# A two-layer expert kernel: its opening rewritten over two DMA queues, GpSimd and PSUM

### What does this kernel compute?

```python
# layer 0: adapter, per batch row b; x is [2, 2048, 512] float32
hidden = gelu(x @ down_W.T + down_b)                      # 128 wide
out    = hidden @ expert_W[idx].T + expert_b[idx]         # where the id is valid, else hidden
hidden = out + domain_emb[idx]
x1     = layernorm(hidden @ up_W.T + up_b + x, 1e-5) * ln_gamma + ln_beta
# layer 1: expert feed-forward, one of 8 experts per batch row
h = gelu(x1 @ Wi[e] + bi[e])                              # 2048 wide
y = layernorm(h @ Wo[e] + bo[e] + x1, 1e-12) * gamma[e] + beta[e]
```

### Which lines change?

SyncE's queue keeps the ids, up_W, the expert's matrix, the token rows and the weights; down_W and the four input chunks are issued by ScalarE on its own queue, ahead of its first activation. `ids_all` is loaded second instead of fourth, and the `valid` flags (L634 to L637) are computed ahead of the split of down_W. SyncE reads one expert number before it issues the expert's load. `up_bias`'s input and the feed-forward vectors are issued later, the first weight chunk earlier, and bi has a semaphore of its own.

GpSimd builds `exp_w` of batch 0, with a wait after each step; VectorE takes the rest of up_W from GpSimd and keeps the bias (`expert_bias`). The adapter's sum and layer norm stay in the PSUM bank up to the last step, which writes `rows` (all tiles). The bias product for `up_b` moves behind the early products, `up_bias(0)` behind the first four `h_rest`, and GpSimd's wait for it into tile 0. `inverse_root` of blocks 2 and 3 moves ahead of `wi_rest` 2 and 3. `WARM` changes.

```diff
 UP_AT, NORM_AT, TURN_AT, SPLIT_AT = (4, 6, 8, 10), (5, 7, 9, 11), (6, 8, 10, 12), (7, 9, 11, 13)
-WARM = (11, 1, 7, 8)
+WARM = (14, 1, 12, 6)
...
         sp.dma_start(ids[:, 0:2, :], ids_d.rearrange("p (i b) -> p i b", b=BATCH)).then_inc(ids_landed, 16)
-        sp.dma_start(down_raw[:, :], down_d).then_inc(down_landed, 16)
-        for k in range(KD):
-            sp.dma_start(xt_raw[:, k, :], xT_d[0, :, k, :]).then_inc(xt_first[k], 16)
-            if k == 0:
-                sp.dma_start(ids_all[:, :], ids_d[:, 0:BATCH].to_broadcast([P, BATCH])).then_inc(ids_all_landed, 16)
+        sp.dma_start(ids_all[:, :], ids_d[:, 0:BATCH].to_broadcast([P, BATCH])).then_inc(ids_all_landed, 16)
...
         sp.dma_start(up_raw, upW_d).then_inc(up_landed, 16)
-        sp.dma_start(up_b[:, 1:2, :], vec0_d[:, 0:1, :].to_broadcast([P, 1, D])).then_inc(up_b_landed, 16)
...
         sp.wait_ge(idx_ready, 2)
-        e0 = [sp.value_load(idx[0:1, 0, b:b + 1], min_val=0, max_val=E0 - 1) for b in range(BATCH)]
+        def load_exp(b):
+            e = sp.value_load(idx[0:1, 0, b:b + 1], min_val=0, max_val=E0 - 1)
+            sp.dma_start(exp_raw[:, b, :], exp_d[e, :, :]).then_inc(exp_landed[b], 16)
+        load_exp(0)
+        for s in range(SUB):
+            sp.dma_start(rows[:, 0, s, :], x_d[0, s, :, :]).then_inc(rows_landed[s], 16)
+            if s == 0:
+                sp.dma_start(up_b[:, 1:2, :], vec0_d[:, 0:1, :].to_broadcast([P, 1, D])).then_inc(up_b_landed, 16)
...
         def load_ffn(b):
-            sp.dma_start(bi[:, b, :], bi_d[e1[b], :, :]).then_inc(ffn_landed[b], 16)
+            sp.dma_start(bi[:, b, :], bi_d[e1[b], :, :]).then_inc(bi_landed[b], 16)
-        sp.dma_start(exp_raw[:, 0, :], exp_d[e0[0], :, :]).then_inc(exp_landed[0], 16)
-        for s in range(SUB):
-            sp.dma_start(rows[:, 0, s, :], x_d[0, s, :, :]).then_inc(rows_landed[s], 16)
+        load_w(0, 0)
...
         sp.dma_start(vec0[:, :, :], vec0_d[:, 1:3, :].to_broadcast([P, 2, D])).then_inc(vec0_landed, 16)
-        load_w(0, 0)
...
         load_w(0, 1)
-        load_ffn(0)
...
         load_w(0, 3)
-        sp.dma_start(exp_raw[:, 1, :], exp_d[e0[1], :, :]).then_inc(exp_landed[1], 16)
+        load_ffn(0)
+        load_exp(1)
...
             load_w(0, c)
+        sp.wait_ge(up_w_ready, 1)
...
+        steps = [0]
+        def step(ins):
+            steps[0] += 1
+            ins.then_inc(pool_step, 1)
+            pool.wait_ge(pool_step, steps[0])
...
                            down_w[:, 0, :, :].bitcast(F32), ALU.subtract).then_inc(down_w_ready, 1)
-        pool.wait_ge(up_w_hi, 1)
-        pool.tensor_tensor(up_w[:, 1, :], up_raw, up_w[:, 0, :].bitcast(F32), ALU.subtract).then_inc(up_w_ready, 1)
+        pool.wait_ge(valid_ready, 1)
+        pool.wait_ge(down_w_ready, 1)
+        step(pool.tensor_scalar(exp_off[:, :], ident[:, :], valid[:, 1, 0:1], None, ALU.mult))
+        pool.wait_ge(exp_landed[0], 16)
+        w = exp_raw[:, 0, 0:A]
+        step(pool.tensor_scalar(w, w, valid[:, 0, 0:1], None, ALU.mult))
+        step(pool.tensor_tensor(w, w, exp_off[:, :], ALU.add))
+        step(pool.tensor_copy(exp_w[:, 0, :], w))
+        pool.tensor_tensor(exp_w[:, 1, :], w, exp_w[:, 0, :].bitcast(F32), ALU.subtract).then_inc(exp_w_ready, 1)
...
         pool.wait_ge(up_b_landed, 16)
...
         wi_rest(0, 1)
+        inverse_root(0, 0, 2)
+        inverse_root(0, 0, 3)
...
         wi_rest(0, 3)
-        inverse_root(0, 0, 2)
-        inverse_root(0, 0, 3)
...
         wo_rest(0, 1)
-        pool.wait_ge(up_b_ready, 1)
-        pool.wait_ge(ffn_landed[0], 32)
+        pool.wait_ge(ffn_landed[0], 16)
...
                     wo_rest(*ahead(t, bt, bu, c + WO_AHEAD)[::2])
+                if c == 3 and isinstance(t, int) and t == 0:
+                    pool.wait_ge(up_b_ready, 1)
...
+        act.dma_start(down_raw[:, :], down_d).then_inc(down_landed, 16)
+        for k in range(KD):
+            act.dma_start(xt_raw[:, k, :], xT_d[0, :, k, :]).then_inc(xt_first[k], 16)
...
-        def normalize(blk, t, subs, row, gamma, beta, eps, done):
+        def normalize(blk, t, subs, part, row, gamma, beta, eps, done):
...
                 dve.wait_ge(sum_ready[blk], SUB * t + s + 1)
-                dve.bn_stats(stats[blk][:, s, :], row(s)).then_inc(stats_ready[blk], 1)
+                dve.bn_stats(stats[blk][:, s, :], part(s)).then_inc(stats_ready[blk], 1)
...
             for s in subs:
-                dve.scalar_tensor_tensor(out=row(s), in0=row(s), scalar=mv[blk][:, s, 0:1], in1=gamma,
+                dve.scalar_tensor_tensor(out=part(s), in0=part(s), scalar=mv[blk][:, s, 0:1], in1=gamma,
...
                 dve.wait_ge(rstd_ready[blk], SUB * t + s + 1)
-                dve.scalar_tensor_tensor(out=row(s), in0=row(s), scalar=rstd[blk][:, s:s + 1], in1=beta,
+                dve.scalar_tensor_tensor(out=row(s), in0=part(s), scalar=rstd[blk][:, s:s + 1], in1=beta,
...
             dve.wait_ge(xb_ready, SUB * u + s + 1)
-            dve.tensor_tensor(r, bank, r, ALU.add).then_inc(sum_ready[0], 1)
-        def adapter_rows(u, subs, parity):
-            normalize(0, u, subs, lambda s: rows[:, parity, s, :], g0, be0, EPS0, x1_ready)
+            dve.tensor_tensor(bank, bank, r, ALU.add).then_inc(sum_ready[0], 1)
+        def adapter_rows(u, subs, parity, bank):
+            normalize(0, u, subs, bank, lambda s: rows[:, parity, s, :], g0, be0, EPS0, x1_ready)
...
-            dve.wait_ge(down_w_ready, 1)
...
             dve.tensor_tensor(exp_w[:, 1, :], w, exp_w[:, 0, :].bitcast(F32), ALU.subtract).then_inc(exp_w_ready, 1)
+        def expert_bias(b):
+            dve.wait_ge(exp_landed[b], 16)
...
+        dve.wait_ge(ids_all_landed, 16)
+        step(dve.tensor_scalar(valid[:, 0, :], ids_all[:, :], 0.0, None, ALU.is_ge))
+        step(dve.tensor_scalar(valid[:, 1, :], ids_all[:, :], float(E0), None, ALU.is_lt))
+        step(dve.tensor_tensor(valid[:, 0, :], valid[:, 0, :], valid[:, 1, :], ALU.mult))
+        dve.tensor_scalar(valid[:, 1, :], valid[:, 0, :], -1.0, 1.0, ALU.mult, ALU.add).then_inc(valid_ready, 1)
...
             xt_rest(0, k)
-            if k == 1:
-                dve.wait_ge(ids_all_landed, 16)
-                step(dve.tensor_scalar(valid[:, 0, :], ids_all[:, :], 0.0, None, ALU.is_ge))
-                step(dve.tensor_scalar(valid[:, 1, :], ids_all[:, :], float(E0), None, ALU.is_lt))
-                step(dve.tensor_tensor(valid[:, 0, :], valid[:, 0, :], valid[:, 1, :], ALU.mult))
-                step(dve.tensor_scalar(valid[:, 1, :], valid[:, 0, :], -1.0, 1.0, ALU.mult, ALU.add))
-        dve.wait_ge(const_ready, 3)
-        expert_matrix(0)
+        dve.wait_ge(up_w_hi, 1)
+        dve.tensor_tensor(up_w[:, 1, :], up_raw, up_w[:, 0, :].bitcast(F32), ALU.subtract).then_inc(up_w_ready, 1)
+        dve.wait_ge(valid_ready, 1)
+        expert_bias(0)
...
         fold_rest(0)
-        adapter_sum(0, 0, 0, acc[:, 0, :])
-        adapter_sum(0, 1, 0, acc[:, 1, :])
+        def acc_part(s):
+            return acc[:, s, :]
+        adapter_sum(0, 0, 0, acc_part(0))
+        adapter_sum(0, 1, 0, acc_part(1))
...
         dve.wait_ge(vec0_landed, 16)
-        adapter_rows(0, (0, 1), 0)
-        adapter_sum(0, 2, 0, acc[:, 2, :])
-        dve.wait_ge(up_b_landed, 16)
-        up_bias(0, ps_h[:, 0, :])
+        adapter_rows(0, (0, 1), 0, acc_part)
+        adapter_sum(0, 2, 0, acc_part(2))
...
         x1t_rest(0, 1, 0)
-        adapter_sum(0, 3, 0, acc[:, 3, :])
-        adapter_rows(0, (2, 3), 0)
+        adapter_sum(0, 3, 0, acc_part(3))
+        adapter_rows(0, (2, 3), 0, acc_part)
...
         x1t_rest(0, 3, 0)
-        dve.wait_ge(ffn_landed[0], 32)
+        dve.wait_ge(bi_landed[0], 16)
...
             h_rest(0, c)
+        up_bias(0, ps0[:, 1, :])
...
                 if c == 2 and isinstance(t, int) and t == 0:
+                    dve.wait_ge(exp_w_ready, 1)
+                    dve.wait_ge(fold_done, 1)
...
                     expert_matrix(1)
+                    expert_bias(1)
...
                 if c == 9 and isinstance(t, int) and t == 0:
-                    dve.wait_ge(ffn_landed[1], 32)
+                    dve.wait_ge(bi_landed[1], 16)
+                    for b in range(BATCH):
+                        dve.wait_ge(ffn_landed[b], 16)
...
                     adapter_sum(t + 1, s, 1 - parity, ps0[:, s % 2, :])
-                    adapter_rows(t + 1, (s,), 1 - parity)
+                    adapter_rows(t + 1, (s,), 1 - parity, lambda s: ps0[:, s % 2, :])
...
             adapter_up(0, 0, s, acc[:, s, :], alone=False)
-        bias_product(0, ps_h[:, 0, :]).then_inc(bias_done, 1)
...
         pe.wait_ge(x1t_split, 2)
-        pe.wait_ge(up_b_ready, 1)
...
             early_products(c, SUB - 1).then_inc(mm1_done, 1)
+        bias_product(0, ps0[:, 1, :]).then_inc(bias_done, 1)
...
```

(7 more changed lines are left out.)

### What does the profiler show before the change?

The page is one execution under the profiler, slowest core; times in us unless marked ns, Lnnn a source line. Parts: engine busy times, 40 slices in busy tenths (PEclk is TensorE's granted clock), DMA queues, the critical chain, the costliest instruction groups (busy, mean ns, idle before and its releaser), DMA issues.

```text
span 791.1 us, 10619 instructions
## 1 busy us (share of the span) xinstructions
PE 765.8 (97%) x3406; PEld 632.6 (80%) x3406; DVE 550.2 (70%) x1067; ACT 348.6 (44%) x602; POOL 493.3 (62%) x398
## 2 busy tenths in 40 slices
PE   5899999999999999999999999999999999999995
PEld 4788888788878888788887888878887888888884
DVE  6856894779946897468956799467994789745115
ACT  3154444534454444444445344543445434443442
POOL 4556765495656776467574867549565677656435
PEclk9899999999999999999999999999999999999998
DMA  8931000120002100027321200022000110001001
GB/s 275 411 110 51 0 1 1 71 89 1 1 0 98 64 1 0 26 94 282 103 80 66 93 0 0 0 83 77 0 0 0 53 53 0 0 14 41 0 1 53
DMA packets 17031, 45.40 MB, mean 57 GB/s; under 512 B 2274, under 2 KB 2530, under 8 KB 16098
## 3 DMA queue, kind: packets, MB, share of 16 engines
q1 hardware_dynamic: 16994, 44.99, 15.9%
HBM read 36.59 MB, written 8.39 MB: 57 GB/s over the span
## 4 chain that ended last, share of the span: by engine, by line
PE 89%; DVE 6%; issue 3%; DMA 1%; ACT 1%; POOL 1%; DVEq 0%; SPq 0%; ACTq 0%
PE acc L707 14%; PE acc L709 14%; PE acc L708 14%; PE ps_h L707 14%; PE ps_h L708 14%; PE ps_h L709 14%; PE ps L707 2%; PE ps L708 2%; PE ps L709 2%; DVE xt L504 1%; DVE rows L586 1%; DVE rows L542 1%; DMA xt_raw<-in_xT 1%; ACT ps_h L412 0%; DVE rows L536 0%
## 5 line engine op out<-in xcount | busy, mean ns | idle before, releaser
L270 POOL TENSOR_TENSOR wi<-w_raw,wi 128x512 fp32r<-128x512 f32 x128 | 166.2, 1299 | 240.9 <-ACT wi L396 240.0
L411 ACT ACTIVATE h<-ps_h,bi_now 128x512 fp32r<-128x512 f32 x126 | 86.9, 690 | 347.4 <-PE ps_h L709 347.3
L575 DVE TENSOR_TENSOR h<-ps_h,h 128x512 fp32r<-128x512 f32 x126 | 86.7, 689 | 163.9 <-ACT ps_h L412 162.9
L707 PE MATMUL acc<-wo,h 128*128 128x512 f32 x512 | 199.5, 390 | 0.0
L709 PE MATMUL acc<-wo,h 128*128 128x512 f32 x512 | 199.4, 389 | 0.0
L708 PE MATMUL acc<-wo,h 128*128 128x512 f32 x512 | 199.4, 389 | 0.0
L707 PE MATMUL ps_h<-x1t,wi 128*128 128x512 f32 (+1 forms) x512 | 197.9, 387 | 0.0
L708 PE MATMUL ps_h<-x1t,wi 128*128 128x512 f32 (+1 forms) x512 | 197.7, 386 | 0.0
L709 PE MATMUL ps_h<-x1t,wi 128*128 128x512 f32 (+1 forms) x512 | 197.6, 386 | 0.0
L276 POOL TENSOR_TENSOR wo<-w_raw,wo 128x512 fp32r<-128x512 f32 x128 | 166.4, 1300 | 7.1 <-ACT wo L402 7.1
L564 DVE STREAM_TRANSPOSE ps<-rows 32x128 f32<-32x128 f32 x448 | 144.6, 323 | 6.5
(11 more groups left out here) (123 smaller groups left out, 582.6 us busy)
## 6 DMA issues: line engine op xcount, KB each, us to landing
w_raw<-in_w SPq DMA_DIRECT2D x32, 512.0 KB, 8.7
rows<-in_x SPq DMA_DIRECT2D x32, 256.0 KB, 2.8
out<-rows SPq DMA_DIRECT2D x32, 256.0 KB, 2.0
xt_raw<-in_xT SPq DMA_DIRECT2D x7, 1024.0 KB, 4.8
vec<-in_vec SPq DMA_DIRECT2D x2, 768.0 KB, 10.7
xt_raw<-in_xT SPq DMA_DIRECT2D x4, 256.0 KB, 5.4
vec<-in_vec SPq DMA_DIRECT2D x1, 512.0 KB, 7.5
down_raw<-in_down SPq DMA_DIRECT2D x1, 256.5 KB, 2.8
```

The costliest lines, as they stand in the source:

```text
L270: pool.tensor_tensor(slot[:, 1], w_raw[:, c, 0, :].rearrange("p (k i) -> p k i", k=KD), slot[:, 0].bitcast(F32), ALU.subtract).then_inc(wi ...
L411: act.activation(h[:, c % H_RING, 0, :], bank, ACT.Gelu, bias=bias)
L575: dve.tensor_tensor(h[:, c % H_RING, 1, :], hidden_bank(t, c), h[:, c % H_RING, 0, :].bitcast(F32), ALU.subtract).then_inc(h_split, 1)
L707: pe.matmul(out, left[0], right[0], start=start, stop=False)
```

### How fast was the old version?

| what | value |
|---|---|
| device time, 3 runs | 791.4 us median (791.22 to 792.25) |
| profiled execution, first to last instruction | 791.1 us |
| mean granted TensorE clock | 0.990 of full |
| PE / PEld busy | 765.8 us (97%) / 632.6 us (80%) |
| DVE / ACT / POOL busy | 550.2 us (70%) / 348.6 us (44%) / 493.3 us (62%) |
| chain that ended last | PE 89%, DVE 6%, issue 3%, DMA 1%, ACT 1%, POOL 1% |

### Faster or slower?

Run time went down by 1.0%.

| | before | after |
|---|---|---|
| device time, median of 4 runs | 791.3 us (789.8 to 792.3) | 783.2 us (782.9 to 784.4) |
| profiled execution, span | 791.1 us | 781.5 us |
| ratio of the times, 95% interval | | 0.990 (0.9886 to 0.9913) |
| mean granted TensorE clock | 0.990 | 0.997 |

What follows compares the result with a forecast made beforehand. TensorE's own work bounds the steady part, so only the first 50 us, one chain across engines, can give time. The gain of 9.95 less 0.55 is 9.4, so 791.4 - 9.4 = 782.0 us, range 779.2 to 786.0.

Steps and rivals of the forecast that it cites:

- three signs of being wrong: Clock of 0.50 in 14 to 20, an input chunk landing after 9.1, or a new TensorE wait starting tile 1.
- First term: Opening chain up to `exp_b`: ready at 14.0 instead of 18.27, a gain of 4.3 us, between 2.4 and 6.5.
- rival C: Input loading: the two queues bring nothing earlier, 0.8 less gain, 782.8 us; chance 0.13.
- Second term: First twelve products after `exp_b`: full TensorE clock instead of half, a gain of 2.4 us, or none.
- Rival A: First twelve products: half clock stays and they cost 2.4 more, 784.4 us; chance 0.14.
- Norm in PSUM: Adapter norm, blocks 0 and 1: last steps 0.65 apart instead of 1.7, normed at 21.45 and 22.1.
- rival B: Norm's last step from PSUM still pays for GpSimd's work, 1.0 on block 1 and 0.9 later, 783.9; chance 0.08.
- Dummies: Ahead of the first transposes: 12 dummy calls of 0.244 end at 22.7, losing 1.2 us of the gain.
- Second half: Blocks 2 and 3 to the first `down_layer`: wait to 30.2 for `wi` 2, start at 39.9 against 49.85, 9.95 gained.
- Bias product: Three matmuls, 0.7 us, ahead of `down_layer(0, 0)`: the fourth product is reached later, costing 0.55 us.
- `up_bias` "fits within 0.1": Start of tile 1: `up_bias(0)` puts 0.65 us ahead of VectorE's input rests, wanted by TensorE 3.5 behind; it fits.
- Steady part: After the opening: 28 last norm steps about 1.0 us shorter on VectorE, but TensorE doesn't wait for them; nothing gained.

Runs made afterwards that it cites:

- e3: The changed kernel with the expert matrix of batch 0 on VectorE again and the rest of up_W on GpSimd; 789.4 us.
- e9: The kernel before with only the expert matrix of batch 0 on GpSimd and the rest of up_W on VectorE; 785.7 us, ratio 0.9937.
- e5: The kernel before with ten more dummy calls on TensorE ahead of the fold product; 789.7 us, ratio 0.9975.
- e6: The kernel before with only down_W and the input chunks issued by ScalarE; 791.0 us beside 792.2, ratio 0.9992.
- e10: e7 with 9 dummy calls instead of 12 ahead of the first transposes; 779.6 us, ratio to before 0.9844.
- e4: The changed kernel with the roots of blocks 2 and 3 behind the rests of `wi` 2 and 3 again; 781.2 us.
- e7: The changed kernel with the roots placed as in e4 and `up_bias(0)` behind the first two input rests of tile 1; 780.25 us.
- e1: The changed kernel with down_W and the four input chunks issued by SyncE again, behind `ids_all`; 783.85 us.
- e11: The kernel before with only the adapter's sum and norm in PSUM, expert matrix on GpSimd and rest of up_W on VectorE; 780.9 us, ratio 0.9862.

### Where the prediction was right and where wrong, step by step

The sum was 9.4; the spans differ by 9.6. The agreement is partly luck, since terms missed in opposite directions: up to the bias product all came 0.8 earlier than put (39.11, not 39.9), and tile 1 gave 0.7 back. Two of the three signs of being wrong that I had named came true, a chunk behind 9.1 and a new wait of TensorE in tile 1, while the time lay in the range.

- **First term, 4.3.** Measured 4.7. The result is near, the way to it is not. The expert's load landed at 9.5 instead of 7.0 and GpSimd's steps took 0.45 to 0.83 instead of 0.45, so `exp_w` came at 12.2 instead of 8.8 and was what the fold waited for; I had named the rest of up_W. The chunk landed at 9.27 instead of 8.3: as far as the chunks go, the mechanism of rival C, and of the Trainium skill's section that I had cited, was true. Both were paid back because the input rests took 0.70 each, where I had one at 1.78: GpSimd waited for the load and then ran 128x128 steps, and left VectorE alone. That moving the matrix off VectorE is what brings `exp_b` forward is shown from both sides by e3 (3.6 later) and e9 (13.2).
- **Second term, 2.4, the clock.** Right against the profiled execution: products 0.23 apart, gaps of 0.36 and 0.42 on TensorE. e5 gives 2.4 by itself, e3 gives 2.4 back. Rival A is out. But the term is no constant of the kernel before: in e6's trace, behind a gap of 2.68, the stretch is shorter and the twelve products lose 0.8.
- **Norm in PSUM.** The last step took 0.70 a block, as put (0.65); rival B is out. With the Trainium skill's surcharge ("VectorE: DVE Perf Modes", section "The TRN2 errata — SBUF-src ops pay a fixed extra latency per instruction") pairs of large steps would take 0.13 more; they took 0.00 to 0.01 more. The trace decides against it here.
- **Dummies, 1.2 lost.** Mis-sized: they ended at 21.95, not 22.7 (0.22 a call instead of 0.244, and an earlier start), 0.8 behind block 0's norm at 21.1. e10 took three calls out and gained 0.7.
- **Second half.** TensorE waited to 29.11 instead of 30.2, for the rest of `wi` 2, as put; it is 1.1 earlier because all before it was 0.4 to 0.75 earlier and two roots took 1.07 instead of 1.39. "Had the roots stayed behind, it would be about 1.8 more": e4 gives 2.0. I had the size of the loss and left it as part of the forecast, which was right. The 9.95 holds 1.1 that I did not name: I counted all early products at 0.12, and before, twelve of them ran at half clock from 41 us.
- **Bias product, 0.55.** From its first matmul (39.11, 10.74 earlier than 49.85) to the fourth product (10.20 earlier) 0.54 is lost. Right.
- **`up_bias` "fits within 0.1".** This step failed: 0.73, and e7 gives back 0.9. I counted 0.65 ahead of the rests and took them at their lone price; instead they cost 1.19 each, where e7, which has them first, shows 0.64.
- **The base.** I took 9.4 from the median of the times, but the trace of before, span 791.1, was of one of the longer executions: beside the experiments its spans were 787.8 to 791.8 (half of the 13 beside e1 at 789.5 or less), with times 1.7 to 1.8 above them. The forecast was 1.2 too low for that reason and not for a term of the sum: by spans it is 791.1 - 9.4 = 781.7 against 781.5. Half-clock stretches that other executions of before have shorter or not at all (e6) are part of those 9.6.
- **Steady part, nothing.** Right: TensorE's busy time from 50 to 770 is unchanged.
- **What the prediction did not ask.** It costed each edit against the whole and never the parts against each other. e11 shows that two of them give 11.0 and the remainder takes 2.3 of it back: 2.0 by the roots' place (e4), about 0.9 by `up_bias` (e7) and 0.5 by the bias product on the path (the trace), against 0.6 brought by the second queue (e1). That comes to 2.8; it does not close, and no run has the bias product's place alone.

### What carries over to other kernels?

Where an opening is one chain over several engines, put work on the path onto an engine that would otherwise wait, and check what stands behind each of its waits: GpSimd stood idle for 4.10 us with TensorE's operand behind it. Price an elementwise instruction by what GpSimd does at that moment, and a TensorE wait by the products behind it as well. Take the base of a forecast from the spans of several executions, where the kernel's times scatter more than the terms, and before you put a half-clock stretch that is gone down to an edit, look at another trace with the same waits.
